# Attention stage of a graph network: TensorE's turn, gates and dense piece of the preceding blocks stand behind a block's last edge group instead of ahead of it

## The chip, the cores and the metric

The kernel runs on one core of a Trainium2 chip. The metric is device time in microseconds (us) of one execution. The engines in the profile are PE (TensorE matmuls), PEld (TensorE weight loads), DVE (VectorE), ACT (ScalarE), POOL (GpSimd) and SP (SyncE). A letter q behind an engine's name is its sequencer or queue.

## The reference, cut to what matters

The network has 3125 nodes with 256 features and 50000 edges. It runs a three-layer SAGE graph convolution, a linear attention, a routed feed-forward, a graph attention (GAT), a second linear mixing and a mixture of experts. The change lies in the graph attention and in the layer norm, gates and transposes that follow it:

```
h = (x @ W).reshape(n, 4, 64)
e = leaky_relu(a_src[src] + a_dst[dst], 0.2)         # one weight per edge and head
num = exp(e - m[dst]);  alpha = num / segment_sum(num, dst)[dst]
out = relu(segment_sum(alpha[:, :, None] * h[src], dst) + bias)
x = x + out + mix(xn)
gates = softmax(layernorm(x) @ gW + gb)              # of the experts that follow
```

The destinations are sorted and drawn as 3125 u^2 with u uniform, so the first blocks of nodes have by far the most edges.

## The kernel before, in words

**Blocks and groups.** The 3125 nodes are 25 blocks of 125. The edges lie in destination order in tiles of 128; four tiles make a group. Blocks 0 and 1 have so many edges that they are done as a dense product: a count matrix of sources by destinations, taken in 25 pieces, one for each block of sources. Blocks 2 to 24 are done by streams of groups. A group that straddles two blocks is worked twice, once as the last group of its block and once as the first of the next.

**One step of the stream** (`edges`, L1907 to L1915 on PE, `edges` with `masks` and `weights` on DVE, L1143 to L1177). GpSimd gathers the source rows of a group into one of five ring slots, SyncE loads its destinations. DVE compares them with the block's nodes (mask, L1147); PE multiplies the mask with a small table (`spread`, L1903), which hands every edge its destination's values; DVE reduces these (L1155), makes the edge weights (L1157, L1159), multiplies the gathered rows with them (L1167) and makes one-hot matrices (two of L1174); PE adds the group up with matmuls into the block's PSUM bank (L1915; four fp32 matmuls, eight records). The work is pipelined by one step: a step issues the mask, spread and reduction of the next group together with the multiply, one-hots and matmuls of its own. In a block's last group the next group is the first of the next block.

**A block** (`stream`, L417 to L438, called by DVE L1246, ACT L1545 and PE L1971). Each of the three engines runs `body(b)`: begin, a loop over the groups but the last, `late(b - 1)`, the last group, end. PE's begin and end are one matmul each that opens (L1920) and closes (L1923) the sum of the block.

**The late piece.** While block b streams, the preceding blocks are finished:
- DVE (L1228 to L1240) finishes the sums of block b-1 (L1200 to L1216), normalises block b-2 (L1223, L1226) and makes the weights of dense piece b-1 (L1136, L1140).
- PE (L1955 to L1964) turns block b-2 (`turned`, L1936, once L1226 is done), makes the gates of block b-3 (`gates`, L1945 and L1946), and multiplies dense piece b-1 (`dense`, L1952, once L1140 is done) into its own two banks.
- ACT (L1520 to L1534) loads rows, takes square roots (L1527, L1528), copies the turned block (L1513, L1514; it waits for PE's turn and for the gates of that late piece) and the gates (L1518), loads the next dense piece (L1485, L1486) and makes its eight products (L1490), on which L1136 of the next block waits.

**Order.** Every engine works its list in the order written here; semaphores join them. ACT's step, `freed` (L1502 to L1506), hands a ring slot back to GpSimd and SyncE, but only where the next group is of the same block; in a block's last group it issues nothing.

Of the kernel before, what the change touches and what calls it, by code (L numbers as in the profile page):

```python
# [39 lines left out]
def build(nc, I, out):  # L40
# [12 lines left out]
    with ExitStack() as ctx:  # L53
# [360 lines left out]

            return PS[0:P, ds(4 + b % 2, 1), :].rearrange("p a n -> p (a n)")

        def stream(eng, begin, step, end, late):  # L417

            def body(b, first, last):

                q0, q1 = [eng.value_load(qrel[0:1, 0, ds(b + k, 1)], min_val=0, max_val=NB * NG) for k in range(2)]
                begin(b)
                with eng.If(q1 > q0):
                    with eng.Fori(q0, q1) as q:
                        step(b, q, b, q + 1)
                if not first:
                    late(b - 1)
                step(b, q1, None if last else b + 1, q1)  # L430
                end(b)
            for b in range(ND, ND + 3):
                body(b, b == ND, False)
            with eng.Fori(ND + 3, NB - 1) as b:
                body(b, False, False)
            body(NB - 1, False, True)
            for b in (NB - 1, NB, NB + 1):
                late(b)  # L438
# [220 lines left out]
        def _(dve):  # L659
# [584 lines left out]
            masks(ND, 0)  # L1244
            weights(ND, 0)
            stream(dve, begin, edges, lambda b: None, late)  # L1246
            dve.wait_ge(s_ln3, NB * 4)
            dve.sem_inc(s_ln3, 2)
# [56 lines left out]
        def _(act):  # L1305
# [11 lines left out]
            for i in range(1, 7 * ND, 2):  # L1317
                b, k = divmod(i, 7)
# [174 lines left out]
            def dense_next(c):  # L1493

                act.wait_ge(s_dense, c + 1)
                act.wait_ge(s_dense_in, c * 32 + 32)
                dense_in(c + 1)

                act.wait_ge(s_dense_w, c * 2 + 2)
                dense_products(c + 1)  # L1500
# [7 lines left out]
            def turned(p):  # L1508
                n = p - ND
                act.wait_ge(s_ln3_T, n + 2)  # L1510

                act.wait_ge(s_gates, n + 1)
                act.activation(rT[:, 0, 0:KC * P], B[2][:, 0:KC * P], ACT.Copy).then_inc(s_ln3_T_out, 1)  # L1513
                act.activation(xT(home(p)), two(B[2]), ACT.Copy).then_inc(s_ln3_T_out, 1)  # L1514
# [27 lines left out]
            act.activation(actw[:, :], eps[0:P, :], ACT.Sqrt)  # L1542
            for c in range(ND):
                dense_next(c)
            stream(act, lambda b: None, freed, lambda b: None, late)  # L1545
            turned(NB + 1)
            for p in (NB, NB + 1):
                gates(p)
# [20 lines left out]
        def _(pe):  # L1569
# [37 lines left out]
            for i in range(7 * ND):  # L1607
                b, k = divmod(i, 7)
# [289 lines left out]
            def spread(b, q):  # L1898

                n = q + (b - ND)  # L1900
                pe.wait_ge(s_onehotT, n + 1)
                for u in range(U):
                    m = pe.matmul(PS[:, ds(4 + n % 2, 1), 24 * u:24 * u + 24].rearrange("p a h -> p (a h)"),  # L1903
                                  ohT[:, ds(n % 2, 1), u * ET:u * ET + ET].rearrange("p a e -> p (a e)"), tabh[:, ds(b, 1), :, :].rearrange("p a k h -> p (a k h)"), start=True, stop=True)
                m.then_inc(s_spread, 1)
# [24 lines left out]
            def turned(p):  # L1930
                n = p - ND
                pe.wait_ge(s_ln3, n * 4 + 8)

                pe.wait_ge(s_ln3_T_out, n * 2 + 3)
                for c in range(KC):
                    m = pe.transpose(B[2][:, c * P:c * P + P], xls[:, c * 128:c * 128 + 128], ident[0:P, 0:P])  # L1936
                m.then_inc(s_ln3_T, 1)

            def gates(p):
                n = p - ND  # L1940
                pe.wait_ge(s_ln3_T_out, n * 2 + 4)

                pe.wait_ge(s_gates_out, n + 1)
                for c in range(KC):
                    pe.matmul(psO[0:P, 0:4], rT[:, 0, c * P:c * P + P], gW[:, c, :], start=(c == 0), stop=False)  # L1945
                pe.matmul(psO[0:P, 0:4], onesh[:, :], mbh[:, 3 * D:3 * D + 4], start=False, stop=True).then_inc(s_gates, 1)  # L1946

            def dense(c):
                pe.wait_ge(s_dense_w, c * 2 + 2)
                for d in range(ND):  # L1950
                    for h in range(4):
                        m = pe.matmul(B[6 + d][0:P, h * 65:h * 65 + 65], wd[:, h, d, :], featd[:, ds(c % 2, 1), h, :].rearrange("p a f -> p (a f)"), start=False, stop=False, skip_group_check=True)  # L1952
                m.then_inc(s_dense, 1)

            def late(p):  # L1955
                if not (isinstance(p, int) and p < ND + 1):
                    turned(p - 1)
                if not (isinstance(p, int) and p < ND + 2):
                    gates(p - 2)
                if not (isinstance(p, int) and p >= NB):  # L1960
                    dense(p)
                if isinstance(p, int) and p == NB - 1:
                    for d in range(ND):
                        pe.matmul(B[6 + d][0:P, 0:GW], zrow[:, 0:P], zrow[:, 0:GW], start=False, stop=True, skip_group_check=True).then_inc(s_sum, 1)  # L1964
# [3 lines left out]
            for c in range(ND):  # L1968
                dense(c)
            spread(ND, 0)  # L1970
            stream(pe, begin, edges, end, late)  # L1971
            turned(NB + 1)
            for p in (NB, NB + 1):
                gates(p)
# [56 lines left out]
```

## Time and profile before

| | us |
|---|---|
| median of 3 runs | 2940.71 (2939.88 to 2947.75) |
| profiled execution, its own time | 2941.41 |
| its span | 2939.60 |
| mean granted TensorE clock | 0.849 |
| busy: TensorE (matmul) / VectorE / GpSimd / ScalarE | 2259.0 / 1620.6 / 1334.9 / 494.4 |

The span is what lies between the first and the last record of the profile; 1.81 us of the execution lie around it. A share of busy time is a mean over the whole span, and the stages differ. The attention stage, in which the change lies, runs from about 2075 to 2700 us. The granted clock is given as a share of 2.4 GHz: 1.00 is 2.4 GHz and 0.50 is 1.2 GHz. "[2.02 <-PE PS L1903]" behind a row of the timeline means that the engine was idle for 2.02 us before it and that a PE instruction of line 1903 ended this; "issue" means that nothing the profile shows ended it.

### The profile page before, as it was taken

Reading aid. Unit: us, or ns where it says so; the run is one execution under the profiler, and the core shown is the slowest. Engines: PE = TensorE matmul, PEld = TensorE weight load, DVE = VectorE, ACT = ScalarE, POOL = GpSimd, SP = SyncE. Lnnn points to the kernel's source line nnn. Section 1 sums busy time; section 2 is a strip of 40 time slices with the busy share of each in tenths; the row PEclk is TensorE's granted clock in tenths of the full one; section 3 lists DMA queues with packets and bytes.
Section 4 is the critical chain, followed back from the end, with each engine's and each line's share of the span. In section 5 each row is a group of like instructions: output and inputs, shape, how many; then the busy total and the mean of one; then the engine's idle time right before and its main releaser. Section 6 shows DMA issues by size and latency. Waiting matters only on the chain. (4 is left out here: it accounts for less than half of the span.)

```text
span 2939.6 us, 48897 instructions
## 1 busy us (share of the span) xinstructions
PE 2259.0 (77%) x9831; PEld 1582.3 (54%) x9832; DVE 1620.6 (55%) x4179; ACT 494.4 (17%) x1224; POOL 1334.9 (45%) x1426
## 2 busy tenths in 40 slices
PE   5947588999678898777777997778677667675987
PEld 3625456666556676555555564444455555554444
DVE  6786145565244452455555953762566666666455
ACT  0010011111001111111111222333011111112222
POOL 0031377776577776776554000431775544441000
PEclk9968789999878999899989998989767676666898
DMA  1022455555555556554433101000553333321000
GB/s 51 0 81 72 121 164 165 166 171 144 145 162 165 169 171 181 169 157 130 124 114 96 23 5 36 23 18 11 128 125 90 93 88 79 79 76 45 12 16 16
DMA packets 171563, 285.06 MB, mean 97 GB/s; under 512 B 73918, under 2 KB 118092, under 8 KB 171529
## 3 DMA queue, kind: packets, MB, share of 16 engines
q0 software_dynamic: 72000, 217.57, 26.8%
q1 hardware_dynamic: 68082, 41.38, 5.1%
q10 hardware_dynamic: 31447, 25.71, 3.0%
q8 instruction: 15, 0.25, 0.0%
q14 instruction: 19, 0.16, 0.0%
HBM read 260.42 MB, written 24.16 MB: 97 GB/s over the span
## 5 line engine op out<-in xcount | busy, mean ns | idle before, releaser
L632 POOL DMA_INDIRECT ring<-tab,idxc x900 | 864.3, 960 | 339.9 <-issue 306.9
L885 DVE TENSOR_SCALAR oh<-iota,boff,dstf 128x125 bf16<-128x125 f32 x1116 | 338.3, 360 | 432.1 <-PE PS L1661 374.6
L1659 PE MATMUL PS<-ring,oh 128*125 x1116 | 366.7, 329 | 205.9 <-SPq L494 102.1
L1661 PE MATMUL PS<-ring,oh 128*125 x2232 | 488.5, 306 | 0.0
L632 POOL DMA_INDIRECT ring<-gtab,idxc x300 | 327.4, 1091 | 304.1 <-issue 263.4
L1659 PEld LDWEIGHTS PS<-ring,oh 128*125 128x125 bf16 x1116 | 160.7, 144 | 331.5 <-issue 262.2
L1915 PE MATMUL PS<-bigq,oh 128*125 x744 | 279.6, 539 | 57.9 <-DVE oh L1174 57.6
L1661 PEld LDWEIGHTS PS<-ring,oh 128*125 128x125 bf16 x2232 | 312.6, 146 | 11.3 <-issue 6.6
L1915 PEld LDWEIGHTS PS<-bigq,oh 128*125 128x125 f32 x744 | 187.5, 265 | 104.1 <-issue 64.4
L1593 PE MATMUL PS<-ring 128*125 128x512 bf16 (+1 forms) x812 | 174.4, 368 | 60.1 <-DVE ring L794 58.7
L1593 PEld LDWEIGHTS PS<-ring 128*125 x812 | 104.7, 141 | 129.9 <-issue 81.8
L647 POOL TENSOR_TENSOR bigv<-bigv 125x512 f32<-125x512 f32 x25 | 35.6, 1423 | 294.1 <-DVE bigv L1064 294.1
L794 DVE TENSOR_SCALAR ring<-ring 128x3126 bf16<-128x3126 f16 x116 | 126.6, 1094 | 37.6 <-PE PS L1593 37.5
L1952 PE MATMUL PS<-pair,wA 125*125 (+1 forms) x400 | 90.4, 419 | 44.6 <-DVE wA L1140 44.6
L1167 DVE TENSOR_TENSOR bigq<-ring,bigq x93 | 113.9, 1225 | 16.5 <-issue 16.3
L1952 PEld LDWEIGHTS PS<-pair,wA 125*125 125x125 f32 x400 | 85.8, 329 | 47.7 <-issue 28.2
L1395 ACT ACTIVATE bigx<-PS 125x256 f32 (+1 forms) x50 | 19.2, 384 | 527.2 <-PE PS L1730 527.2
L609 POOL COPY idxc<-idx 128x12 int32 (+1 forms) x124 | 31.5, 254 | 164.0 <-SPq L494 100.9
L1690 PE MATMUL PS<-bigx,wB 125*125 125x256 f32 x300 | 79.1, 426 | 35.0 <-DMA wB<-adj 22.1
L1727 PE MATMUL PS<-wA,rT 128*125 128x256 f32 x300 | 97.0, 451 | 3.0 <-ACT rT L1360 2.9
L1730 PE MATMUL PS<-wA,rT 128*125 128x256 f32 x300 | 93.1, 437 | 0.0
L1690 PEld LDWEIGHTS PS<-bigx,wB 125*125 125x125 f32 x300 | 62.6, 213 | 50.7 <-issue 28.1
(414 smaller groups left out, 3389.0 us busy)
## 6 DMA issues: line engine op xcount, KB each, us to landing
ring<-tab,idxc POOLq DMA_INDIRECT x900
tab<-scratch ACTq DMA_DIRECT2D x50, 187.5 KB
bigq<-drow SPq DMA_DIRECT2D x75, 125.0 KB
wB<-adj SPq DMA_DIRECT2D x25, 305.2 KB
ring<-gtab,idxc POOLq DMA_INDIRECT x300
scratch<-in_x_dram ACTq DMA_DIRECT2D x25, 125.0 KB
gtab<-bigv SPq DMA_DIRECT2D x25, 125.0 KB
pair<-gtab ACTq DMA_DIRECT2D x25, 125.0 KB
```

What stands on the lines that cost most here:

```text
L632: pool.indirect_dma_start(out=to[:, t, 0:width], out_offset=None, in_=table[:, :], in_offset=bass.IndirectOffsetOnAxis(ap=idxc[:, t:t + 1] ...
L794: dve.tensor_scalar(ohS[u % 2], siota, srcf[:, ds(q % NG * U + u, 1)], None, ALU.is_equal).then_inc(s_src_onehot, 1)
L885: dve.tensor_scalar(ohb[:, u, :], iota[:, :], boff[:, ds(b, 1)], dstf[:, ds((q + base) % NG * U + u, 1)], ALU.add, ALU.is_equal).then_inc( ...
L1167: dve.tensor_tensor(w[:, :, 0:D].rearrange("p u (h f) -> p u h f", h=4), G[:, ds(q % AHEAD * U, U), 0:D].rearrange("p u (h f) -> p u h f", ...
L1593: m = pe.matmul(B[k][0:P, 0:n], ohD[:, ds((q + b) % 2 * U + u, 1), :].rearrange("p a n -> p (a n)"), ohS[u % 2][:, 512 * k:512 * k + n], s ...
L1659: pe.matmul(S, ohb[:, u, :], row(2 * D, 3 * D + 1), start=first and u == 0, stop=False, skip_group_check=True)
L1661: m = pe.matmul(S[:, 0:D], ohb[:, u, :], row(k * D, k * D + D), start=False, stop=False, skip_group_check=True)
L1690: m = pe.matmul(S, adjr[:, c, :], x1_all[:, c, :], start=(c == 0), stop=(c == NB - 1))
L1727: pe.matmul(O, rT[:, 0, c * P:c * P + P], WrT[:, L, c, :], start=(c == 0), stop=False)
L1730: m = pe.matmul(O, rT[:, 1, c * P:c * P + P], WlT[:, L, c, :], start=False, stop=(c == KC - 1))
L1915: pe.matmul(S, oh[:, u, :], wh[:, ds(n % 2 * U + u, 1), :].rearrange("p a d -> p (a d)"), start=False, stop=False, skip_group_check=True). ...
L1952: m = pe.matmul(B[6 + d][0:P, h * 65:h * 65 + 65], wd[:, h, d, :], featd[:, ds(c % 2, 1), h, :].rearrange("p a f -> p (a f)"), start=False ...
```

## The change

`stream` gets a parameter `behind`. With it, `late(b - 1)` is issued behind the last group and behind `end(b)`, no longer ahead of them. ACT and PE pass it, DVE does not, so DVE's order stays as it is.

```diff
@@ stream
-        def stream(eng, begin, step, end, late):
+        def stream(eng, begin, step, end, late, behind=False):
...
                 with eng.If(q1 > q0):
                     with eng.Fori(q0, q1) as q:
                         step(b, q, b, q + 1)
-                if not first:
+                if not first and not behind:
                     late(b - 1)
                 step(b, q1, None if last else b + 1, q1)
                 end(b)
+                if not first and behind:
+                    late(b - 1)
@@ scalar
-            stream(act, lambda b: None, freed, lambda b: None, late)
+            stream(act, lambda b: None, freed, lambda b: None, late, behind=True)
@@ tensor
-            stream(pe, begin, edges, end, late)
+            stream(pe, begin, edges, end, late, behind=True)
```

## Rows read from the trace of the kernel before

**Rows 1.** Windows, attention stage: PE, PEld, DVE, ACT, POOL busy; clock; DMA; GB/s.
```profile
2075.00:2660.30 585.30, 408.86 (x1587) 308.35 (x1588) 375.40 (x919) 91.21 (x269) 311.88 (x306) 0.70 0.37 93
```
**Rows 2.** Waits, 2108 to 2661 us: waiter <- releaser: total us, times, longest.
```profile
DVE ed L1155 <- PE PS L1903: 42.1, 21, 2.0
...
POOL ring L632 <- ACTq L1506: 39.2, 7, 12.5
```
**Rows 3.** Groups by line, 2108.5 to 2660.3: count, busy, mean ns, idle before, releasers.
```profile
L1167 DVE TENSOR_TENSOR bigq<-ring,bigq x82 | 100.4, 1225 | 13.4 <-issue 13.2
...
L1147 DVE TENSOR_SCALAR bigq<-bigq,dcol x82 | 29.5, 360 | 44.2 <-issue 40.0 <-SPq L561 4.3
```
**Rows 4.** Timeline, DVE around one block end: start, us, engine, line, instruction, count.
```profile
2259.30 0.74 DVE L1174 TENSOR_TENSOR oh<-iotab,dstf 128x250 f32 x2
...
2262.06 0.26 DVE L1155 TENSOR_REDUCE ed<-PS 128x32 f32 x1 [2.02 <-PE PS L1903]
...
2264.95 0.29 DVE L1181 TENSOR_SCALAR iotab<-iota,boff 128x125 f32 x1 [1.94 <-issue]
...
2267.53 0.74 DVE L1174 TENSOR_TENSOR oh<-iotab,dstf 128x250 f32 x2
...
2268.19 0.25 DVE L1155 TENSOR_REDUCE ed<-PS 128x32 f32 x1
...
2272.31 0.25 DVE L1155 TENSOR_REDUCE ed<-PS 128x32 f32 x1
...
2286.24 1.19 DVE L1136 TENSOR_TENSOR wA<-wA 125x1000 f32<-125x1000 f32 x1
```
**Rows 5.** Timeline, PE and ACT at the same block end.
```profile
2255.49 0.66 PE L1936 MATMUL PS<-ident,scratch 125*128 125x125 f32 x2 [3.81 <-DVE scratch L1226]
...
2256.72 0.26 PE L1946 MATMUL PS<-wB,onesh 3*125 3x4 bf16 x1
...
2258.18 3.62 PE L1952 MATMUL PS<-pair,wA 125*125 x16 [1.20 <-DVE wA L1140]
2258.60 3.26 ACT L1490 ACTIVATE wA<-bigv 125x250 f32<-125x250 f32 x8 [0.80 <-DVE wA L1140]
...
2261.59 0.31 PE L1903 MATMUL PS<-tabh,bigq 125*128 x4
...
2261.75 3.81 PE L1915 MATMUL PS<-bigq,oh 128*125 x8
...
2265.49 0.45 PE L1923 MATMUL PS<-zrow 1*125 1x260 bf16 x1
...
2265.76 0.28 PE L1920 MATMUL PS<-zrow 1*125 1x260 bf16 x1
...
2268.15 2.84 PE L1915 MATMUL PS<-bigq,oh 128*125 x8 [1.00 <-DVE oh L1174]
```
**Rows 6.** Windows: clock through that block end (columns as in rows 1).
```profile
2251.70:2255.50 3.80, 0.01 (x1) 0.01 (x1) 3.00 (x10) 0.41 (x2) 3.03 (x5) 1.00 0.55 163
...
2258.10:2261.70 3.60, 3.52 (x19) 3.52 (x20) 1.95 (x4) 3.10 (x8) 0.71 (x1) 0.50 0.46 129
2261.70:2265.40 3.70, 3.70 (x13) 2.50 (x11) 0.91 (x4) 0.16 (x1) 0.00 (x0) 0.50 0.03 8
2265.80:2269.10 3.30, 1.84 (x10) 1.24 (x9) 2.71 (x7) 0.00 (x0) 0.42 (x1) 1.00 0.02 9
```
**Rows 7.** Lines 1952, 1945, 1923, whole span: count, ns min/median/max, first and last start.
```profile
L1952 PE MATMUL PS<-pair,wA x400: 415/417/474, 2060.4 to 2691.1; 125*125 x101, 125*125 125x65 f32 x33
L1945 PEld LDWEIGHTS PS<-wB,rT x100: 183/331/335, 2198.3 to 2704.5; 128*125 128x125 f32 x100
L1923 PE MATMUL PS<-zrow x23: 320/359/472, 2108.5 to 2681.6; 1*125 1x260 bf16 x23
```
**Rows 8.** Timeline, DVE behind the last block's stream.
```profile
2682.14 0.16 DVE L1202 TENSOR_TENSOR rs<-PS,bigv 125x4 f32<-125x4 f32 x1 [5.55 <-PE PS L1923]
...
2685.45 1.19 DVE L1136 TENSOR_TENSOR wA<-wA 125x1000 f32<-125x1000 f32 x1
```

## The prediction

> **What bounds the kernel now.** The page's shares come first, but they are means over stages, and the change touches one, the attention stage. The view by windows, read for that stage alone, shows TensorE busy 409 of 585 us and VectorE 375, at a mean granted clock of 0.70 [rows 1]. Neither is full, so the question is which chain of waits sets the pace. The view of waits over the block ends (2108 to 2661 us) gives the one that matters: VectorE's reduction at L1155 waits 42.1 us, 21 times, at most 2.0, for TensorE's spread at L1903 [rows 2]. The groups of that stretch give the rest: in 82 steps of VectorE the mask at L1147 idles 44.2 us, 40.0 of it on its own issue and 4.3 on the gathers [rows 3]. So VectorE sets the pace of the stage, the gathers do not, and VectorE waits for TensorE once per block.
>
> The timeline of one block end shows why. VectorE has its last one-hot pair ready at about 2260.0 (starts 2259.30, 0.74 long) and reduces only at 2262.06, after an idle of 2.02 [rows 4]. TensorE meanwhile turns and gates (2255.49 to 2257.0), then does the dense piece from 2258.18, and only then the spread, at 2261.59, that the reduction needs, and the group's eight matmuls at 2261.75 [rows 5].
>
> **The change part by part.**
>
> *ScalarE.* Its step in the last group issues nothing (it releases a slot only where the next block is the same one), and its end is empty. Moving its late piece behind both moves no instruction past another: cost nothing, gain nothing by itself. All that follows is TensorE's order.
>
> *TensorE, what goes.* Turn, gates and dense piece no longer stand ahead of the last group's spread. The spread then needs only VectorE's mask, which in VectorE's order lies ahead of the multiply of 1.22 us [rows 3] that ends where L1174 starts, 2259.30: so it was done by about 2258.3 at the latest. In an ordinary step the reduction starts 0.66 behind the start of L1174 (2267.53, 2268.19) [rows 4]; here that makes 2259.30 + 0.66 = 2259.96 instead of 2262.06. Gain 2.10 per block end; the view of waits says 42.1 / 21 = 2.0 [rows 2].
>
> *What is late next.* VectorE carries on 2.1 us earlier: begin (L1181) at 2262.85 instead of 2264.95, first one-hot pair of the next block 2.58 later, at 2265.43, and its reduction would start at 2266.09 [rows 4]. It needs the next block's first spread, and this now stands on TensorE behind everything moved. That chain, in half-clock durations from this block end [rows 5]:
> - the group's first matmul 0.62 behind L1174 (2267.53 to 2268.15): 2259.92
> - eight matmuls until the closing matmul (2261.75 to 2265.49): 3.74, so 2263.66; closing matmul until the next (2265.49 to 2265.76): 0.27, so 2263.93
> - turn and gates (2255.49 to the last at 2256.72, and about 0.15 until the next could start): 1.38, so 2265.31
> - dense piece (2258.18 to 2261.59): 3.41, so 2268.72
> - opening matmul 0.25, so 2268.97; spread to reduction (2261.59 to 2262.06): 0.47, so 2269.44.
>
> Before, the same reduction started at 2268.19. So at half clock the 2.10 comes back as a wait of 3.35, and a block end loses 1.25 us. In the steps after it TensorE catches up: at half clock a step costs it 3.74 and 0.31 for the spread [rows 5], 4.05, inside VectorE's period of 4.12 (2268.19 to 2272.31 [rows 4]); so the loss is taken once per block and is not made up.
>
> *TensorE's clock.* The loss depends on it. The view by windows of this block end: 1.00 while the engine idles from 2251.7 to 2255.5, then 0.50 during the dense piece, which kept it busy for 3.52 of 3.60 us, and 0.50 for 3.70 us of group matmuls without a break; it is back at 1.00 behind them [rows 6]. Over all blocks the dense matmuls never ran above half clock (415 to 474 ns), while the closing matmul was quick (320) in some and slow (472) in others, median 359: by the end of the group the clock had risen in somewhat more than half of the block ends [rows 7]. The changed kernel has an idle stretch of some 7 us ahead of every last group, not one broken by turn and gates, so every group starts at half clock. Nothing stands between the group and the dense piece any more, so where the clock rises with the group's end, turn, gates and dense piece run at full clock, which no row shows for the dense piece. Bounds: 3.41 as it is, and less by the ratio of the same kind of weight load at both levels (183 against 331 ns [rows 7]): 1.89. Turn and gates by that ratio 0.76. The chain then ends at 2263.93 + 0.76 + 1.89 + 0.15 + 0.47 = 2267.20, a gain of 1.0 per block end. A rise in the middle of it lies between the two.
>
> How often? Before, a busy engine stood ahead of the group, and still only about half rose in time. With an idle one ahead I take fewer, 8 of 21 (an estimate between none and that half), and 13 at half clock: 13 x 1.25 - 8 x 1.0 = +8.3 us.
>
> The Trainium skill ("TensorE: Matmul & The Clock Gate", "Why this matters for your kernels") says to keep TensorE continuously busy to reach full clock and to avoid idle gaps. By its second half every group starts at half clock, as I take it. By its first half the changed chain, which has no break, should get to full clock in every block: that is the third rival below. The rows from 2258.10 to 2265.40, busy throughout at 0.50, speak against counting on it.
>
> *What follows on ScalarE.* Its turn copy waits for TensorE's turn and gates; these now end at about 2265.4 instead of 2257.0, so its eight products end 8.4 later, at 2270.3 instead of 2261.86 [rows 5]. VectorE asks for them in the next block's L1136 (2286.24 here [rows 4]; a block of two steps asks 8 us earlier, and all 2 earlier): covered by 6 us or more. The two loads on ScalarE's queue ahead of the products move with them. The slot release of the next block's first group stands behind the products and comes about 2 us later. GpSimd's gathers already wait up to 12.5 us for releases [rows 2], and yet VectorE waits 4.3 us in all for gathers [rows 3]: cost nothing. Without that cover it would be 2 us per block, 42 us.
>
> *The tail.* Behind the last block nothing is left that hides the products. VectorE's L1202 waited 5.55 for the closing matmul [rows 8]; the group no longer stands behind the dense piece there, so its closing matmul comes some 1.8 earlier, at about 2679.9 by the durations above. But L1136, 3.3 behind it (2682.14 to 2685.45), then waits for products that are made only behind the moved turn and gates: 0.27 and 1.38 for closing, turn and gates, about 1.6 for copies and the issue of two loads, 3.26 for the products [rows 5], so 2686.4 against 2685.45. Cost +1.0.
>
> *Sum.* +8.3 + 1.0 = +9.3 on the profiled execution's 2941.41 (span 2939.60 and 1.81 around it): 2950.7. The median shown is 0.70 lower, so 2950.0. Its own range, for 5 to 11 of 21 block ends at the better clock, and 1.25 and 1.0 each wrong by 0.15: 2940 to 2960.
>
> **The rivals.**
> 1. *Half clock throughout.* If the group alone never lifts the clock, all 21 ends lose 1.25: +26.3 + 1.0, 2968. For it: dense matmuls never ran above half clock. Against it: group matmuls alone filled the 3.70 us ahead of a rise.
> 2. *Nothing either way.* Gain and wait meet within the measurement, 2941: the two ends per block lie on both sides of nothing, and 12 of 21 at the better clock make it zero.
> 3. *Faster by the clock.* Place: turn, gates and dense piece behind the group. Price: 2.25 per block end that changes sides. From 17 of 21 on the kernel is faster by 0.3%; with all 21 it is 21 x 1.0 - 1.0 less, 2921. For it: no gap remains in the chain. Against it: two stretches, busy without a break, at 0.50 [rows 6].
> 4. *The wait does not arise.* If TensorE could take the next block's spread ahead of the queued dense matmuls, the 2.1 would stay: 21 x 2.0 off and 1.0 on, 2900. Against it: before, the mask was done at 2258.3 and its spread still ran behind all sixteen dense matmuls, at 2261.59.
>
> **How the numbers follow.** Forecast 0.55, rival 1 0.17, rival 2 0.15, rival 3 0.10, rival 4 0.03. Three tenths of a per cent, 8.8 us, is about what a measurement of this kernel can tell from no change; the forecast lies just beyond it. Of its 0.55 I count 0.30 slower and 0.25 the same: slower 0.30 + 0.17 = 0.47, same 0.25 + 0.15 = 0.40, faster 0.10 + 0.03 = 0.13. The range 2935 to 2969 holds the forecast, rivals 1 and 2 and the near side of 3.
>
> **What would show it.** Right: the wait of L1155 for L1903 stays, but at the first step of a block instead of its last group, at 21 places of 1 to 3.4 us; the reduction of the last group without a wait; L1952 with two kinds of durations, most still 415; block lengths of two kinds, about 1.2 longer and 1.0 shorter than before. Wrong: no wait of L1155 at a first step (rival 4); L1952 quick in nearly all blocks (rival 3) or in none (rival 1); new waits of L1136 for L1490 or of L1147 for L561, which I priced at nothing.

## The result and the profile after

The changed kernel takes 2955.18 us (median of 5, 2951.06 to 2964.61) against 2941.25 for the kernel before beside it (median of 5): ratio 1.0051, 95% interval 1.0029 to 1.0073. It is slower, as forecast, by 13.9 us where 9.3 were forecast. The profiled execution took 2951.06 (span 2949.2), 9.65 over the one of before. Between the last one-hot pair of the first streamed block (2105.97 us before, 2102.03 after) and the first reduction of the last block (2663.35 before, 2671.56 after) the two traces differ by +12.1. What lies ahead of that differs by -3.9, with no instruction changed there, and what lies behind by +1.4.

Lines behind the edit have moved by two: L1155 is now L1157, L1903 L1905, L1952 L1954, L1174 L1176, L434 L436. The kernels of the experiments have moved further, by what each edit puts in; there the names of the tiles tell which instruction it is. First the stage by windows, in the columns of [rows 1].

```profile
2075.00:2660.30 585.30, 386.46 (x1542) 276.99 (x1542) 369.64 (x906) 87.18 (x258) 309.21 (x301) 0.71 0.36 92
```

In the same 585.3 us VectorE got 906 instructions done instead of 919 [rows 1], at nearly the same mean clock (0.71 against 0.70); TensorE is busy 22 us less. So no engine became the bound; a wait did. The waits over the block ends (2105 to 2666 us; waiter, releaser, total us, times, longest), and the two VectorE groups of [rows 3]:

```profile
DVE ed L1157 <- PE PS L1905: 50.4, 20, 3.8
...
POOL ring L634 <- ACTq L1508: 42.4, 8, 13.1
```

```profile
L1169 DVE TENSOR_TENSOR bigq<-ring,bigq x82 | 100.5, 1225 | 13.6 <-issue 13.6
...
L1149 DVE TENSOR_SCALAR bigq<-bigq,dcol x82 | 29.3, 357 | 42.2 <-issue 38.5 <-SPq L563 3.5
```

The gathers cost VectorE 3.5 us instead of 4.3: no loss there. The reduction's wait for TensorE's spread did not go: 50.4 us over 20 places where 42.1 over 21 stood [rows 2], and up to 3.8 instead of 2.0. One block end shows where it moved (start, us, engine, line, instruction, count):

```profile
2590.05 0.66 PE L1905 MATMUL PS<-tabh,bigq 125*128 x4 [6.31 <-DVE bigq L1149]
2590.76 0.74 DVE L1176 TENSOR_TENSOR oh<-iotab,dstf 128x250 f32 x2
2591.38 3.82 PE L1917 MATMUL PS<-bigq,oh 128*125 x8 [0.66 <-DVE oh L1176]
2591.42 0.25 DVE L1157 TENSOR_REDUCE ed<-PS 128x32 f32 x1
...
2595.13 0.47 PE L1925 MATMUL PS<-zrow 1*125 1x260 bf16 x1
...
2595.53 0.68 PE L1938 MATMUL PS<-ident,scratch 125*128 125x125 f32 x2
...
2596.60 0.21 PE L1948 MATMUL PS<-wB,onesh 3*125 3x4 bf16 x1
2596.74 1.96 PE L1954 MATMUL PS<-pair,wA 125*125 x16
2596.87 0.74 DVE L1176 TENSOR_TENSOR oh<-iotab,dstf 128x250 f32 x2
...
2598.92 0.32 PE L1922 MATMUL PS<-zrow 1*125 1x260 bf16 x1 [0.22 <-issue]
2599.73 0.66 PE L1905 MATMUL PS<-tabh,bigq 125*128 x4 [0.49 <-issue]
2600.56 0.26 DVE L1157 TENSOR_REDUCE ed<-PS 128x32 f32 x1 [2.95 <-PE PS L1905]
```

The last group's reduction starts 0.66 behind L1176 without a wait, as forecast; the next block's first one waits 2.95 (1.3 to 3.8 over the 21 ends; this is one of the longer ones). And the dense piece is quick: sixteen matmuls in 1.96 us. But TensorE then stands idle, twice, "<-issue", that is, waiting for nothing that the profile shows, while VectorE waits for the spread. The clock of that end, and the dense matmuls of the whole span (min, median and max in ns; 415, 417 and 474 before [rows 7]):

```profile
2591.40:2595.10 3.70, 3.70 (x8) 2.44 (x8) 0.93 (x5) 0.00 (x0) 0.00 (x0) 0.50 0.00 0
...
2596.20:2598.90 2.70, 2.50 (x22) 2.33 (x20) 1.41 (x3) 1.20 (x5) 0.00 (x0) 0.97 0.05 8
```

```profile
L1954 PE MATMUL PS<-pair,wA x400: 222/273/475, 2056.5 to 2699.8; 125*125 x101, 125*125 125x65 f32 x33
```

The group at half clock (1.2 GHz), the dense piece near full (2.4). What holds TensorE is its sequencer (PEldq). Its records at this end, on the loop's branch and on the reads of the next block's two bounds (times to 0.1 us):

```profile
L436 PEldq COMPARE_BRANCH  x1: 214/214/214, 2596.9 to 2596.9; - x1
```

```profile
L423 PEldq FUSED_REGOPS  x3: 46/157/168, 2597.6 to 2598.4; - x3
...
L423 PEldq TENSOR_LOAD <-qrel x2: 302/302/303, 2597.2 to 2598.0; - x2
```

The branch comes as the dense piece begins to run (2596.74), the second read ends at 2598.3, the opening matmul follows at 2598.92, and behind it the set-up of the inner loop and the spread at 2599.73. From the branch to the spread the sequencer's records follow one another, never as much as 0.2 us apart. From the dense piece's start to the spread that is 2.99 us, of which its work at full clock covers under 2. In the kernel before, the same records stand here:

```profile
L434 PEldq COMPARE_BRANCH  x1: 218/218/218, 2260.7 to 2260.7; - x1
```

```profile
L423 PEldq TENSOR_LOAD <-qrel x2: 304/306/307, 2261.0 to 2261.8; - x2
```

There the branch came when the dense piece had been running for 2.5 us, and the reads were over at 2262.1, while the last group's eight matmuls ran until 2265.5 [rows 5]: the turn of the loop was free because 3.8 us of group work stood in the queue behind it.

### The profile page after: what moved, and what is told of

Read it like the earlier page. It is cut to its first block and busy times, and to the rows that moved or that the text cites. A ratio compares the mean times of both kernels' runs of the same rounds, so it can differ in the third digit from the quotient of the medians.

```text
span 2949.2 us, 48897 instructions
## 1 busy us (share of the span) xinstructions
PE 2241.0 (76%) x9831; PEld 1557.4 (53%) x9832; DVE 1624.1 (55%) x4179; ACT 494.0 (17%) x1224; POOL 1337.4 (45%) x1426
## 5 line engine op out<-in xcount | busy, mean ns | idle before, releaser
L1917 PE MATMUL PS<-bigq,oh 128*125 x744 | 288.3, 553 | 58.4 <-DVE oh L1176 52.5
L1917 PEld LDWEIGHTS PS<-bigq,oh 128*125 128x125 f32 x744 | 193.8, 274 | 109.1 <-issue 67.2
L1905 PE MATMUL PS<-tabh,bigq 125*128 (+1 forms) x372 | 51.7, 192 | 150.4 <-DVE bigq L1149 141.7
L1905 PEld LDWEIGHTS PS<-tabh,bigq 125*128 (+1 forms) x372 | 35.4, 106 | 194.4 <-issue 180.5
```

The source lines that it names most:

```text
L1917: pe.matmul(S, oh[:, u, :], wh[:, ds(n % 2 * U + u, 1), :].rearrange("p a d -> p (a d)"), start=False, stop=False, skip_group_check=True). ...
```

## The experiments

Each kernel ran beside the kernel before; ratios are to that. The theory of the sequencer: where the clock is full, the loop's turn on TensorE's sequencer (branch, two reads, registers, set-up) sets the next block's first spread. Its rival is the sum of the prediction: the matmuls alone do, and the clock decides.

The table has, from one trace of each kernel, the 21 block ends by the clock of their dense piece, the mean start of the next block's first reduction behind the start of the last group's first one-hot (a working over all ends, as 2600.56 - 2590.76 = 9.80 above; in brackets the mean of the ends at full clock / at half), 21 times its difference from the kernel before, and the measured difference of medians.

| kernel | ends full / half | first reduction, us | x 21 | measured, us |
|---|---|---|---|---|
| before | 0 / 21 | 8.78 | | |
| after | 20 / 1 | 9.31 (9.24 / 10.61) | +11 | +13.9 |
| after, 2 more reads | 16 / 5 | 10.58 (10.35 / 11.34) | +38 | +41.7 |
| loop written out, reads behind | 11 / 10 | 9.44 (8.37 / 10.61) | +14 | +16.1 |
| loop written out, reads ahead | 13 / 8 | 8.92 (7.97 / 10.47) | +3 | +8.4 |
| dense piece alone behind | 6 / 15 | 8.87 (8.11 / 9.17) | +2 | +0.2 |
| turn and gates alone behind | 0 / 21 | 8.79 | 0 | +2.7 |
| after, warmed | 19 / 2 | 7.62 (7.31 / 10.61) | -24 | -22.6 |
| reads ahead, warmed | 20 / 1 | 6.88 (6.69 / 10.61) | -40 | -35.3 |
| dense piece a block later | not in the chain | 6.69 | -44 | -46.9 |

The measured differences follow this one distance within 6 us. Some 6.8 of it pass without any wait for TensorE (the last row has none); the rest is waiting.

**Two more reads on TensorE's sequencer.** Their values are unused; the same edit in the kernel after and in the kernel before.

```
 for _ in range(extra):          # extra=2 for TensorE
     eng.value_load(qrel[0:1, 0, ds(b, 1)], ...)
```

> The changed kernel, and TensorE's sequencer reads two more values (unused) beside the block's two bounds at the head of each of the 23 blocks. Sequencer theory: at a block end TensorE's first spread now stands behind the sequencer's turn of the loop (branch, two reads of a bound, opening matmul), because the dense piece is the last work queued and covers only about 1.8 us of its 3; two more reads (0.75 each by the trace) come on top at 21 block ends, so 25 to 33 us slower than the changed kernel: about 2985, ratio to the kernel before 1.014 to 1.017. Rival (the matmuls that were moved hold the spread, as my sum had it): the sequencer runs ahead of the queued matmuls and two reads are hidden, so as the changed kernel, ratio about 1.005.

Ratio 1.0138 [1.0123, 1.0153], a shade under what the theory gave: 2982.64 us, 27.5 more than the kernel after. From the start of the dense piece's last matmul to the spread it typically takes 2.6 us instead of 1.3 where the clock is full. The first reduction's wait:

```profile
DVE ed L1159 <- PE PS L1907: 76.1, 20, 4.5
```

> The kernel before with the same two more reads. Both theories: the eight matmuls of the last group (3.5 us at half clock) are queued behind the dense piece and cover the turn of the loop and two more reads: no change, ratio 1.000 within 0.003. If it is slower as well, reads cost something that has nothing to do with where the late piece stands.

Ratio 1.0000 [0.9991, 1.0009], and the wait is that of [rows 2] to the tenth:

```profile
DVE ed L1157 <- PE PS L1905: 42.1, 21, 2.0
```

The same two reads cost 1.1 to 1.3 us per block end at full clock in one order (10.35 against 9.24; 2.6 against 1.3) and nothing in the other. No sum of matmuls gives that: the turn is on the path after the change and was not before. This is the plainest evidence for the theory. The trace of the kernel after has more of it: the first two of its 21 ends stand ahead of the loop, so no branch lies behind their dense piece, and there the change gained (7.60 and 8.00 against 8.17 and 8.34 before).

**The loop written out.** TensorE's loop over blocks becomes straight code; both bounds of the next block are read behind the moved work, or ahead of it.

```
 end(b)
 if b < NB - 1: q0, q1 = bound(b + 1), bound(b + 2)   # ahead
 if b > ND: late(b - 1)
 ...                                    # or: the reads here, behind
```

> The changed kernel with TensorE's loop over blocks written out (no loop branch between blocks, waits on constants), its two bounds read where they were, behind the late piece. Sequencer theory: the loop branch of some 0.5 us goes from 21 block ends, about 10 us faster than the changed kernel, ratio to before about 1.001 to 1.003. Rival (matmuls): as the changed kernel, 1.005.

> As the one written out, but the next block's two bounds are read ahead of the late piece. Sequencer theory: the reads now lie beside the last group's matmuls, the first spread follows the dense piece, and a block end gains 1.0 to 1.4 us on the changed kernel, 20 to 30 us in all, and 12 to 18 us on the one that reads behind; ratio to before 0.995 to 0.998. Rival (matmuls): no difference between the two written-out kernels.

Reads behind: 1.0054 [1.0041, 1.0068]. Reads ahead: 1.0035 [1.0022, 1.0047]. Both missed, and on the slow side: the second should have been faster than the kernel before. In the ends at full clock the turn did go (reads ahead: 7.97 instead of 9.24, the spread 0.46 behind the start of the dense piece's last matmul instead of 1.3), but the ends at full clock became fewer, 13 and 11 instead of 20. Where the reads stand made no difference there: in both kernels the typical full-clock end has the spread 2.14 behind the dense piece's start. With the reads behind, the first starts with the dense piece and the second is over about 1.0 later, inside its 1.96. So the two reads alone fit behind the dense piece even at full clock; the whole turn, with branch and registers, does not. That the two kernels still differ comes from how many ends rose to full clock and how early. One that stayed at half clock, reads ahead:

```profile
2591.91 0.74 DVE L1193 TENSOR_TENSOR oh<-iotab,dstf 128x250 f32 x2
...
2592.53 3.82 PE L1934 MATMUL PS<-bigq,oh 128*125 x8 [0.68 <-DVE oh L1193]
2596.28 0.47 PE L1942 MATMUL PS<-zrow 1*125 1x260 bf16 x1
2596.68 0.68 PE L1955 MATMUL PS<-ident,scratch 125*128 125x125 f32 x2
...
2598.12 3.62 PE L1971 MATMUL PS<-pair,wA 125*125 125x65 f32 x16
2601.67 0.47 PE L1939 MATMUL PS<-zrow 1*125 1x260 bf16 x1
2602.07 0.28 PE L1922 MATMUL PS<-tabh,bigq 125*128 125x24 bf16 x4
...
2602.52 0.26 DVE L1174 TENSOR_REDUCE ed<-PS 128x32 f32 x1 [3.76 <-PE PS L1922]
```

No idle on TensorE in it: this is the rival's chain, matmul behind matmul, 10.61 us from 2591.91 to the reduction. So both theories hold, each at its clock. Why these two kernels miss the rise so often, and the kernel after in its profiled run only once, is open; the first 3.8 us of the chain are the same matmuls in all of them.

**One part of the change alone.** The dense piece behind and turn and gates ahead as before, or the reverse; ScalarE as before in both.

```
 late(b - 1)        # dense alone behind: turned, gates; else: dense
 step(b, q1, None if last else b + 1, q1)
 end(b)
 behind(b - 1)      # dense alone behind: dense; else: turned, gates
```

> Half of the change: turn and gates stay ahead of the last group, only the dense piece goes behind it. Sequencer theory: the first reduction comes 1.2 us earlier than in the changed kernel, 8.0 to 8.6 behind the last one-hot pair at full clock and 9.4 at half, against 8.88 before; ratio 0.997 to 1.003. Rival (matmuls alone): 8.0 at half clock and under 6.8 at full, ratio 0.985 to 0.994.

Ratio 0.9993 [0.9983, 1.0003]. The gain at the last group and the wait at the next cancel: without turn and gates (1.44 us in the chain above) the half-clock chain is 10.61 - 1.44 = 9.17, as measured. The full-clock ends, 8.11, are what the sequencer theory gave; the rival had them under 6.8.

> The other half: turn and gates behind the last group, the dense piece ahead of it as before. Both theories: the last reduction waits as before (2.74), and turn and gates (1.4) fit behind the group before the first spread is due, with the turn of the loop hidden behind the group's matmuls: ratio 1.000 to 1.003. If turn and gates behind the group cost what they cost in the changed kernel, 1.2 us per block end, the ratio is 1.009.

Ratio 1.0009 [0.9996, 1.0021]. The last reduction is where it was before, 2.74 behind the one-hot, and nothing is gained: turn and gates ahead of the group were never on the path.

```profile
DVE ed L1159 <- PE PS L1907: 42.2, 22, 2.0
```

**The clock by itself.** Eleven matmuls into unused columns, extra work only, fill TensorE's idle stretch ahead of each last group; the outputs are untouched. Lines here lie four behind those of the kernel before: its L1136 is L1140 in the rows.

```
 warm(b - 1)        # ahead of the last group
 # 11 x pe.matmul(B[6][:, 260:512], ident, sW1[:, 0, 0:252], ...)
 #      the last 3 behind the semaphore of VectorE's L1136
```

> The changed kernel with eleven matmuls more per block (128x252 fp32, into columns that nothing reads) in TensorE's idle stretch ahead of the last group, the last three behind L1136. They add work and take nothing away. If the clock at the last group sets what the moved chain costs, the group and the rest run at full clock: dense piece begins 3.5 behind the last one-hot pair, and with the sequencer's turn of the loop (3.0) and the spread the first reduction comes at 7.3 instead of 9.3 (8.88 before): ratio 0.988 to 0.992. Without the sequencer it would be under 6.8 and the ratio 0.985. If the clock does not matter, it is slower than the changed kernel by what the extra matmuls overrun their gap: 1.005 to 1.015.

Ratio 0.9923 [0.9906, 0.9940], a shade above what was expected: the 19 ends at full clock have the 7.3 of the sequencer theory (7.31), two stayed at half. The mean clock is 0.885 instead of 0.852. One end:

```profile
2588.43 1.54 PE L1973 MATMUL PS<-wB,ident 128*128 128x252 f32 x6 [1.20 <-DVE wA L1140]
2590.52 0.64 PE L1907 MATMUL PS<-tabh,bigq 125*128 x4 [0.54 <-DVE bigq L1151]
2591.84 2.01 PE L1919 MATMUL PS<-bigq,oh 128*125 x8 [0.68 <-DVE oh L1178]
...
2594.87 1.96 PE L1956 MATMUL PS<-pair,wA 125*125 x16
...
2597.85 0.65 PE L1907 MATMUL PS<-tabh,bigq 125*128 x4 [0.44 <-issue]
```

The group now takes 2.01 instead of 3.82. The dense piece takes 1.96 as in the kernel after, and still 2.98 us pass from its start to the spread: the turn has no clock to gain from.

> Both cures of the changed kernel's block end at once: TensorE's loop over blocks written out with the bounds read ahead of the late piece, and the eleven extra matmuls per block in its idle stretch. If the sequencer's turn of the loop and the clock are the whole of the loss, the chain behind the group ends at 6.6 behind the last one-hot pair wherever the group starts at full clock, below VectorE's own 6.77, so the wait for the first spread goes in those blocks; ratio 0.984 to 0.988. If something else holds the spread, the wait stays at 0.5 us or more and the ratio above 0.989.

Ratio 0.9883 [0.9866, 0.9899], just beyond what was expected; the profiled run, 2895.91, was the quickest of four. Turn taken out and clock held, its wait is nearly gone:

```profile
DVE ed L1176 <- PE PS L1924: 3.9, 2, 3.8
```

One end of it, dense piece to spread in 2.14 us without an idle:

```profile
2556.89 1.96 PE L1973 MATMUL PS<-pair,wA 125*125 125x65 f32 x16
2558.78 0.32 PE L1941 MATMUL PS<-zrow 1*125 1x260 bf16 x1
2559.03 0.26 PE L1924 MATMUL PS<-tabh,bigq 125*128 125x24 bf16 x4
```

**A version that beats both.** The order of the kernel before, but TensorE does each dense piece one block later, and ahead of turn and gates; the closing matmuls behind the last dense piece move with it. By then the weights that it waited 1.20 for (L1140) [rows 5] have long been made.

```
 def late(p):
     dense(p - 1)      # was dense(p), behind turn and gates
     turned(p - 1)
     gates(p - 2)
```

> The order of before (turn and gates ahead of the last group), but the dense piece runs one block later and first: TensorE's late piece begins with the piece whose weights VectorE made a block ago, while VectorE still finishes sums. Both theories see nothing left ahead of the spread and nothing behind the group: last reduction 0.66 behind the last one-hot pair instead of 2.74, first reduction of the next block 6.8 behind it instead of 8.88, so 2.1 us per block end, 21 times, about 2897, ratio 0.984 to 0.988. If the turn of the loop on TensorE were slow by itself and not because the dense piece stands last, the first reduction would wait here too.

2893.66 us, ratio 0.9841 [0.9824, 0.9858].

```profile
2243.97 0.43 DVE L1200 TENSOR_TENSOR scratch<-st,bigv 125x256 f32<-125x256 f32 x1 [0.35 <-issue]
2244.46 1.86 PE L1952 MATMUL PS<-pair,wA 125*125 x16
2248.43 0.51 PE L1936 MATMUL PS<-ident,scratch 125*128 125x125 f32 x2 [2.12 <-DVE scratch L1226]
...
2251.55 0.66 PE L1903 MATMUL PS<-tabh,bigq 125*128 x4 [1.72 <-DVE bigq L1147]
2252.25 0.74 DVE L1174 TENSOR_TENSOR oh<-iotab,dstf 128x250 f32 x2
2252.86 3.39 PE L1915 MATMUL PS<-bigq,oh 128*125 x7 [0.65 <-DVE oh L1174]
2252.91 0.25 DVE L1155 TENSOR_REDUCE ed<-PS 128x32 f32 x1
```

The dense piece now runs 1.86 us in TensorE's idle stretch, the spread waits for VectorE's mask and not the other way round, the reduction comes 0.66 behind the one-hot, and the loop's turn has the group in front of it again. The 2.1 per block end that the change was to gain is kept: 21 x 2.1 is 44 of the 47 us.

## Why the prediction was right, and where it was not

The place was right, with its mechanism: the wait moved from a block's last group to the next block's first step. Direction and size came out as well, 2950.0 forecast and 2955.18 measured, but that is largely luck, since two errors hid each other. With the 20 full-clock ends of the trace and the prediction's own prices the sum would have been 1 x 1.25 - 20 x 1.0 + 1.0 = -17.8, faster.

- *TensorE, what goes* (2.10 per end): right. The last reduction starts 0.66 behind the one-hot, 2.08 earlier than the 2.74 of before.
- *What is late next*, at half clock (reduction 10.14 behind L1174, loss 1.25): right chain, sized short. Measured 10.61, in the one such end of the kernel after as in the lines above: the dense piece 3.55 instead of 3.41, closing matmul 0.40 instead of 0.27, opening matmul 0.40 instead of 0.25. Against the mean of before, 8.78, the loss is 1.83.
- *TensorE's clock*, the step that failed. "8 of 21" ends at full clock: it was 20 in the profiled run, so the prediction's own sign against it, "L1952 quick in nearly all blocks", came. "A gain of 1.0" at such an end: it was a loss, 9.24 against 8.78. The sum went through matmuls alone and priced the loop's turn at nothing without naming what hid it: the last group, which the change takes away from there. The chain at full clock, from the end shown: 0.62 to the group, 3.75 group, 0.40 closing, 1.21 turn and gates, 2.99 from the dense piece's start to the spread, 0.83 to the reduction, in all 9.80, where the prediction's terms make 7.90; its 1.89 for the dense piece is inside the 2.99 and does not set it. Of the 1.90 between them 0.95 lies between dense piece and spread, and 0.36 between spread and reduction: the spread's four matmuls now come at the sequencer's pace, 0.66 us instead of 0.31. The other 0.6 are closing matmul, turn and gates, which in this end still ran at half clock (0.50 from 2595.1 to 2596.2).
- *The sum*: 13 x 1.25 - 8 x 1.0 = +8.3 was forecast, 20 x 0.46 + 1 x 1.83 = +11.0 is what the ends make; the trace has +12.1 for their stretch. The tail, from the last block's first reduction to the next L1136, grew by 0.5 instead of 1.0 (22.10 to 22.57).
- *What follows on ScalarE* and the gathers: nothing, as priced. L1147's wait for gathers went from 4.3 to 3.5 us.

The third rival's condition came true, at least 17 ends of 21 at full clock, and its time (2921) did not: its price of 2.25 per end that changes sides measures 10.61 - 9.24 = 1.37, because the turn of the loop holds the chain up from below and the clock rises only in the course of the chain. The Trainium skill ("TensorE: Matmul & The Clock Gate", "Why this matters for your kernels") says to keep TensorE continuously busy to reach full clock. That held in this trace, with the dense piece at full clock in 20 ends of 21; it held in only 13 and 11 of 21 in the two kernels with the loop written out. "No L1155 wait at a first step" (rival 4) was refuted at every end.

The other four runs of the kernel after are 4 to 14 us longer than the profiled one. Six more ends at half clock, at 1.37 each, would make 8. The two longest, 2964.61 and 2961.28, do have the lowest mean clocks, 0.848 and 0.845 against 0.852 to 0.854 in the other three; but these runs have no trace of their own, so this was not shown.

## What to carry to other kernels

When a block of work is moved behind the last thing of a loop's body, look at what the sequencer does at the loop's end and what ran meanwhile: a turn of the loop with reads of its bounds takes about 3 us here (2.87 from the branch to the spread in the end shown), free so long as that much queued work stands behind the point at which the sequencer gets on. Move work into an idle stretch of its engine, not only out of the way of one wait: the dense piece taken one block later made the kernel 47 us quicker (ratio 0.9841); put behind the last group it gained nothing by itself (0.9993), and with turn and gates it cost 14 us. And price a moved chain at both clocks and, separately, by what it cannot go below.

## What was not expected of the hardware

- In the kernel after, TensorE's sequencer stood still (no record of it) ahead of every loop branch, 2.5 to 3.7 us long, and went on as the dense piece started, with 15 of its 16 matmuls and their weight loads still to come (19 of 19 looped ends, at both clocks). With the loop written out and the reads behind, the first read came as the dense piece started too, in 20 of 21 ends. It looks as if the sequencer can run ahead by some 16 such matmuls with their loads and no further; that limit is inferred, not tested. In the kernel before it did not stand still there (0.2 us at most ahead of the branch, 17 matmuls left): its records stop at 2255.8, go on at 2258.03, as L1140 has made the dense weights (2257.99), and from there run without a stop to the branch at 2260.7.
- The clock rose by the dense piece in 20 of 21 ends although TensorE had been idle for 6.31 us ahead of the last spread in the end shown, whose matmuls ran at 0.50. In the kernel before, with the dense piece first, none of 21 had a quick one [rows 7].
- Useless matmuls made the kernel quicker: eleven per block took the ratio from 1.0051 [1.0029, 1.0073] to 0.9923 [0.9906, 0.9940].
